# Filter stage of a four-layer graph network: the order of the phases on TensorE and ScalarE within a step

## The chip, the cores and the metric

One core of a Trainium2 chip. The time is device microseconds of one execution of the whole kernel; the kernel before has a median of 6168.8 us in three runs (6163.86 to 6179.82).

## The reference

The kernel computes four graph layers over 50000 nodes with rows of 128 numbers and 25000 edges. Each layer reads `relu(layernorm(x))` and adds its result to `x`. The change lies in the fourth, a continuous-filter convolution: for each edge a filter is computed from its 50 attributes, scaled by a cosine cut-off of its weight, and multiplied onto the projected row of its source node; the products are summed by destination.

```python
h = jnp.maximum(_layernorm(x, axis=-1), 0.0)
x = x + _L3_gnn_ref(h, edge_index, edge_weight, edge_attr_50, ...)

C = 0.5 * (jnp.cos(edge_weight * (jnp.pi / CUTOFF)) + 1.0)
W = _ssp(edge_attr @ mlp_w1 + mlp_b1) @ mlp_w2 + mlp_b2     # _ssp(v) = softplus(v) - log 2
W = W * C[:, None]
h = x @ lin1_w
msg = h[src] * W
agg = jax.ops.segment_sum(msg, dst, num_segments=n_nodes)
out = _ssp(agg @ lin2_w + lin2_b) @ lin_w + lin_b
```

## The kernel before, in words

The program is a chain of stages: a first norm, the sorting of the edges by source and by destination, attention, the node network, the messages and updates of the second layer, the hyperbolic third layer, the filter stage (`filter_messages`, line 2445) and the last update (`last_update`). Each stage has its own buffers and semaphores and ends with a barrier over all engines.

The filter stage works on the edges sorted by destination, in 50 chunks of 512 edges (J = 4 tiles of 128 edges). For each chunk:

- GpSimd gathers 512 rows of the layer's input, by the edges' source, with four indirect DMAs into `rows` (`gather_rows`, line 1305 in the profile, called at 2504; tile `edge_rows`). The ring has R = 4 buffers: chunk c is gathered when `move` of chunk c-4 is done. SyncE loads the chunk's attributes with two DMAs (line 2490), when `turn_attr` of chunk c-4 is done.
- VectorE: `move` (line 2592) subtracts a constant row, `measure` (2598) and `moments` (2607) give mean and variance of each edge's row. ScalarE: `spread_log` (2517) and `spread` (2522) make 1/std by logarithm and exponential. VectorE: `cut` (2613) and `cut_shift` (2618) fold the cosine into scale and bias. ScalarE: `apply` (2558), four activations, makes the normed rows `hin`.
- TensorE: `turn_h` (2663), four transposes of `hin` into bank psH. ScalarE: `take_h` (2532) copies it to `hT`. TensorE: `project_h` (2674), a matmul into psL. ScalarE: `take_rows` (2537) copies it to `hl`.
- TensorE: `turn_attr` (2656), four transposes of the attributes into psA. ScalarE: `take_attr` (2527) copies it to `aT`. TensorE: `project_attr` (2669), a matmul into psV, of which there are two banks. ScalarE: `magnitude` (2542), `decay` (2547), `logarithm` (2552), and VectorE: `soften` (2624), make the shifted softplus; `soften` reads psV too. TensorE: `filt` (2679), a matmul into psW, two banks.
- VectorE: `product` (2631) makes the message from psW and `hl`. TensorE: `back` (2685), four transposes into psR. VectorE: `add` (2637), four links of the running sum by destination, each waiting for the one before.

A profile row of a 128x512 f32 matmul stands for half of one call (two passes), one of 128x128 for one transpose.

Every engine runs its own list of phases with `each_phases` (line 84): step k of an engine runs, in the order of the list, each phase f with lag i for chunk k - i. The list of VectorE, which stays, is

```python
each_phases(dve, n, [(10, add), (8, product), (2, cut), (0, move), (2, cut_shift), (4, soften), (0, measure),
                     (0, moments)], R)
```

The engines take their instructions strictly in this order; between engines there are only semaphores. The waits that the argument speaks of, with the chunk they ask for: `project_attr(c)` waits for `take_attr(c)` and, because psV has two banks, for `soften(c-2)`; `turn_attr(c)` for `take_attr(c-1)` (one bank psA); `turn_h(c)` for `apply(c)` and `take_h(c-1)`; `project_h(c)` for `take_h(c)` and `take_rows(c-1)`; `back(c)` for `product(c)` and the four links of `add(c-1)`; `add(c)` for `back(c)`; `spread_log(c)` for `moments(c)`; `take_attr(c)` for `turn_attr(c)`. The steps run free of one another: no barrier stands between them.

Of the kernel before, what the change touches and what calls it, by code (L numbers as in the profile page):

```python
# [13 lines left out]
R = 4  # L14
# [54 lines left out]
def each(eng, n, body, ring=2, peel=1):  # L69


    front = min(peel * ring, n)
    loops = max((n - front - 1) // ring, 0)
    for c in range(front):
        body(c, c % ring)
    if loops:
        with eng.Fori(peel, peel + loops) as i:
            for u in range(ring):
                body(i * ring + u, u)
    for c in range(front + loops * ring, n):  # L80
        body(c, c % ring)


def each_phases(eng, n, phases, ring=2, counts=None):

    phases = [f if isinstance(f, tuple) else (i, f) for i, f in enumerate(phases)]
    lags = max(i for i, f in phases) + 1
    counts = counts or [n] * len(phases)  # L90

    peel = -(-(lags + ring - 1) // ring)

    def body(c, u):
        for i, f in phases:
            if f is not None and not (isinstance(c, int) and c < i):
                f(c - i, (u - i) % ring)
    each(eng, n, body, ring, peel)
    for c in range(n, max(counts) + lags - 1):
        for (i, f), many in zip(phases, counts):  # L100
            if f is not None and c - i < many:
                f(c - i, (c - i) % ring)
# [2342 lines left out]
def filter_messages(nc, k, s, plan, L3, attr_sorted, out, edges, carry, still_rows):  # L2445
# [4 lines left out]
    with Stage(nc, "edge3") as st:  # L2450
# [23 lines left out]
        n = s.echunks  # L2474
        big = 1.5 * 2.0 ** 23
        with st.run() as block:

            @block.sync
            def _(sp):
                sp.wait_ge(padded, 2)  # L2480
                for dst, src in ((w1[0:NG, :], L3["mlp_w1"][:, :]), (w2[:], L3["mlp_w2"][:, :]), (lin1[:], L3["lin1_w"][:, :]),
                                 (b1[:], column(L3["mlp_b1"])), (b2[:], column(L3["mlp_b2"]))):
                    sp.dma_start(dst, src).then_inc(weights, 16)

                def load(c, u):

                    after(sp, A_ps, c - R + 1)
                    steps = J // AV
                    for i in range(steps):
                        sp.dma_start(attr_in[:, u, i * AV:(i + 1) * AV, 0:NG],  # L2490
                                     attr_sorted[bass.ds((c * steps + i) * P, P), :].rearrange("p (v g) -> p v g", v=AV)
                                     ).then_inc(attr_got[u], 16)
                each(sp, n, load, R)
# [12 lines left out]
            @block.scalar  # L2506
            def _(act):
                act.wait_ge(weights, 80)
                act.wait_ge(turns, 1)

                nc.scalar.activation(cosine[:], phase[:], ACT.Sin, scale=2.0 * math.pi).then_inc(sin_done, 1)
                act.preload_act_table_set(EXP_LN_SET)

                def spread_log(c, u):
                    act.wait_ge(mv_done, c + 1)
                    after(act, scale_done, c)
                    nc.scalar.activation(vlog[:], mv[:, u, :, 1], ACT.Ln, bias=k.eps_col[:]).then_inc(vlog_done, 1)

                def spread(c, u):
                    act.wait_ge(vlog_done, c + 1)  # L2520
                    after(act, cut_done, c - 1)
                    nc.scalar.activation(scale[:, u % 2, :], vlog[:], ACT.Exp, scale=-0.5).then_inc(scale_done, 1)

                def take_attr(c, u):
                    act.wait_ge(A_ps, c + 1)
                    after(act, V_ps, c - 1)
                    nc.scalar.copy(aT[:, u % 2, :], psA[:]).then_inc(A_sb, 1)

                def take_h(c, u):
                    act.wait_ge(H_ps, c + 1)  # L2530
                    after(act, L_ps, c - 1)
                    nc.scalar.copy(hT[:, u % 2, :], psH[:]).then_inc(H_sb, 1)

                def take_rows(c, u):
                    act.wait_ge(L_ps, c + 1)
                    after(act, msg_done, c - 1)
                    nc.scalar.copy(hl[:, u % 2, :], psL[:]).then_inc(L_sb, 1)

                def magnitude(c, u):
                    act.wait_ge(V_ps, c + 1)  # L2540
                    after(act, dec_done, c - 1)
                    nc.scalar.activation(mag[:, u % 2, :], psV[u % 2][:], ACT.Abs, bias=b1[:]).then_inc(mag_done, 1)

                def decay(c, u):
                    act.wait_ge(mag_done, c + 1)
                    after(act, log_done, c - 1)
                    nc.scalar.activation(dec[:, u % 2, :], mag[:, u % 2, :], ACT.Exp, scale=-1.0).then_inc(dec_done, 1)

                def logarithm(c, u):
                    act.wait_ge(dec_done, c + 1)  # L2550
                    after(act, soft_done, c - 1)
                    nc.scalar.activation(log[:, u % 2, :], dec[:, u % 2, :], ACT.Ln, bias=k.half_col[:], scale=0.5).then_inc(log_done, 1)

                def apply(c, u):
                    act.wait_ge(bias_done, c + 1)
                    after(act, H_ps, c - R + 1)
                    for j in range(J):
                        last = nc.scalar.activation(hin[:, u, j, :], moved[:, u, j, :], ACT.Relu, bias=cut_bias[:, u, j:j + 1],
                                                    scale=cut_scale[:, u, j:j + 1])
                    last.then_inc(h_done, 1)  # L2560
                each_phases(act, n, [(1, spread_log), (1, take_attr), (7, take_rows), (3, magnitude), (5, take_h), (3, decay), (1, spread),
                                     (3, apply), (3, logarithm)], R)

            @block.vector
# [81 lines left out]
            @block.tensor  # L2646
            def _(pe):
                pe.wait_ge(weights, 80)
                nc.tensor.matmul(psA[:, 0:1], w2[:], b1[:], start=True, stop=True).then_inc(shift_ps, 1)
                pe.wait_ge(shifted, 2)  # L2650

                def turn_attr(c, u):
                    landed(pe, attr_got, c, u, J // AV)
                    after(pe, A_sb, c)
                    for q in range(J):
                        last = nc.tensor.transpose(psA[:, q * P:(q + 1) * P], attr_in[:, u, q, :], k.ident[:])
                    last.then_inc(A_ps, 1)

                def turn_h(c, u):
                    pe.wait_ge(h_done, c + 1)  # L2660
                    after(pe, H_sb, c)
                    for q in range(J):
                        last = nc.tensor.transpose(psH[:, q * P:(q + 1) * P], hin[:, u, q, :], k.ident[:])
                    last.then_inc(H_ps, 1)

                def project_attr(c, u):
                    pe.wait_ge(A_sb, c + 1)
                    after(pe, soft_done, c - 1)
                    nc.tensor.matmul(psV[u % 2][:], w1[:], aT[:, u % 2, :], start=True, stop=True).then_inc(V_ps, 1)

                def project_h(c, u):
                    pe.wait_ge(H_sb, c + 1)
                    after(pe, L_sb, c)
                    nc.tensor.matmul(psL[:], lin1[:], hT[:, u % 2, :], start=True, stop=True).then_inc(L_ps, 1)

                def filt(c, u):
                    pe.wait_ge(soft_done, c + 1)
                    after(pe, msg_done, c - 1)
                    nc.tensor.matmul(psW[u % 2][:], w2[:], soft[:, u, :], start=True, stop=True).then_inc(W_ps, 1)

                def back(c, u):
                    pe.wait_ge(msg_done, c + 1)
                    after(pe, chain, c * J)
                    for q in range(J):
                        last = nc.tensor.transpose(psR[:, q * D:(q + 1) * D], msg[:, u % 2, q * P:(q + 1) * P], k.ident[:])
                    last.then_inc(R_ps, 1)
                each_phases(pe, n, [(0, turn_attr), (2, project_attr), (4, turn_h), (6, project_h), (7, filt), (9, back)], R)
                pe.wait_ge(chain, n * J)
                nc.tensor.matmul(psA[:, 0:D], plan.carry[:], edges[:, s.T * D:], start=True, stop=True).then_inc(carried, 1)

# [190 lines left out]
```

## Time and profile before

| | us |
|---|---|
| median of 3 runs (lowest, highest) | 6168.8 (6163.86, 6179.82) |
| the profiled execution | 6162.93 |
| its span | 6161.2 |

| engine | busy us in the span | share |
|---|---|---|
| TensorE | 3823.8 | 62% |
| VectorE | 4077.8 | 66% |
| ScalarE | 3160.3 | 51% |
| GpSimd | 2923.6 | 47% |

The shares are means over a dozen stages with different limits. For a change in one stage, the rows of that stage count: find its stretch in the span, then who waits for whom in an even part of it, then one step instruction by instruction. The granted clock is a share of TensorE's full 2.4 GHz; it has two levels, 1.0 and 0.5.

### The profile page before, as it was taken

How to read it: one execution, taken by the hardware profiler on the slowest of the kernel's cores; microseconds unless marked ns; L12 is line 12 of the kernel's file. 1: busy time of each engine (PE TensorE's matmuls, PEld its weight loads, DVE VectorE, ACT ScalarE, POOL GpSimd, SP SyncE). 2: the span in 40 equal slices, each digit the busy share in tenths (PEclk: the TensorE clock that was granted, in tenths of full speed). 3: DMA queues.
4: the chain of work that ended last, by engine and by line, in shares of the span. 5: the costliest groups of instructions: out<-in, count | busy, mean ns of one | idle time of the engine just before them, and what ended most of it. 6: DMA issues, size and time to landing. Idle time of an engine off the chain costs nothing. (4 is left out here: it accounts for less than half of the span.)

```text
span 6161.2 us, 95096 instructions
## 1 busy us (share of the span) xinstructions
PE 3823.8 (62%) x17445; PEld 2440.7 (40%) x17457; DVE 4077.8 (66%) x15964; ACT 3160.3 (51%) x9373; POOL 2923.6 (47%) x2841
## 2 busy tenths in 40 slices
PE   8888403999978856999943467766100043465664
PEld 5535203999964533444421245544100011133332
DVE  7699625999979953222267677778588878544463
ACT  7736302555534633555567555555466655555453
POOL 0026575666643621222200367757777744653257
PEclk9999756999999965999965699888555565677787
DMA  7700011110100037333368789876222233311022
GB/s 262 243 1 1 17 50 36 31 30 30 31 21 1 1 128 230 92 91 91 92 230 294 254 280 287 284 223 186 89 76 75 74 119 106 113 44 36 19 76 69
DMA packets 487168, 679.63 MB, mean 110 GB/s; under 512 B 126008, under 2 KB 260842, under 8 KB 486996
## 3 DMA queue, kind: packets, MB, share of 16 engines
q1 hardware_dynamic: 394452, 529.96, 26.4%
q0 software_dynamic: 92544, 147.98, 8.7%
q14 instruction: 138, 1.13, 0.1%
q8 instruction: 34, 0.56, 0.0%
HBM read 363.70 MB, written 329.33 MB: 112 GB/s over the span
## 5 line engine op out<-in xcount | busy, mean ns | idle before, releaser
L1305 POOL DMA_INDIRECT edge_from_rows<-normed_stream,edge_twice x200 | 213.3, 1067 | 489.1 <-DVE edge_twice L1576 383.5
L1274 ACT ACTIVATE mlp_g<-mlp_psG,mlp_b 128x512 f32<-128x512 f32 x392 | 269.3, 687 | 333.4 <-PE mlp_psG L1250 333.0
L1289 DVE SCALAR_TENSOR_TENSOR mlp_u<-mlp_psU,mlp_b,mlp_t 128x512 f32<-128x512 f32 x98 | 73.6, 751 | 532.5 <-PE mlp_psU L1256 532.5
L1305 POOL DMA_INDIRECT mlp_attr_rows<-in_edge_attr,dst_edge x200 | 199.1, 996 | 469.2 <-DMA attr_sorted<-mlp_attr_rows 429.5
L1084 PE MATMUL attend_psM<-ident,attend_prod 128*128 128x128 f32 x3200 | 390.1, 275 | 0.8 <-DVE attend_prod L1006 0.8
L936 POOL DMA_INDIRECT attend_hs<-normed,attend_gidx x200 | 282.4, 1412 | 221.3 <-ACT attend_gidx L1018 185.7
L1084 PEld LDWEIGHTS attend_psM<-ident,attend_prod 128*128 128x128 f32 x3200 | 382.8, 192 | 3.7 <-DVE attend_prod L1006 1.4
L1250 PE MATMUL mlp_psG<-mlp_t,mlp_w 128*128 128x512 f32 x784 | 355.5, 596 | 14.0 <-ACT mlp_t L1268 14.0
L2397 PE MATMUL fold_psF<-dst_through,ones 128*128 128x1 f32 x2 | 0.6, 348 | 584.2 <-PEq L141 584.2
L1256 PE MATMUL mlp_psU<-mlp_g,mlp_w 128*128 128x512 f32 x784 | 352.3, 592 | 0.0
L1305 POOL DMA_INDIRECT edge_rows<-out,dst_other x200 | 201.8, 1009 | 229.2 <-DVE edge_moved L2592 177.1
L1312 POOL DMA_INDIRECT out<-fold_y,dst_last x200 | 198.3, 992 | 219.2 <-ACT fold_y L2365 168.2
L316 POOL DMA_INDIRECT rec_src<-sort_in_src_outrec,sort_in_src_place x196 | 190.4, 971 | 216.9 <-DVE sort_in_src_outrec L386 177.1
L316 POOL DMA_INDIRECT rec_dst<-sort_in_dst_outrec,sort_in_dst_place x196 | 190.2, 971 | 216.2 <-DVE sort_in_dst_outrec L386 176.3
L1410 PE MATMUL norm_psZ<-ident,norm_z 128*128 128x128 f32 x392 | 109.1, 434 | 246.5 <-ACT norm_z L1396 246.5
L1312 POOL DMA_INDIRECT normed<-update_h,dst_last x200 | 208.7, 1043 | 104.1 <-issue 53.6
L944 POOL DMA_INDIRECT attended<-attend_y,attend_sidx x200 | 218.1, 1090 | 77.3 <-issue 58.2
L963 DVE TENSOR_TENSOR attend_prod<-attend_qvk 128x1024 f32<-128x1024 f32 x200 | 242.8, 1214 | 9.4 <-ACT attend_qvk L1033 9.4
L1006 DVE TENSOR_TENSOR attend_prod<-attend_prob,attend_qvk 128x1024 f32<-128x1024 f32 x200 | 243.4, 1217 | 2.4 <-PE attend_psM L1084 2.2
L1312 POOL DMA_INDIRECT out<-update_y,dst_last x200 | 200.8, 1004 | 85.1 <-issue 60.4
L1305 POOL DMA_INDIRECT edge_rows<-normed_stream,dst_key x200 | 208.0, 1040 | 66.6 <-issue 65.4
L968 DVE TENSOR_REDUCE attend_score<-attend_prod 128x64 f32<-128x1024 f32 x200 | 239.4, 1197 | 0.1
(575 smaller groups left out, 13525.8 us busy)
## 6 DMA issues: line engine op xcount, KB each, us to landing
normed_stream<-norm_xh SPq DMA_DIRECT2D x98, 512.0 KB, 2.9
edge_xh<-normed_stream SPq DMA_DIRECT2D x196, 256.0 KB, 5.8
norm_xin<-in_x SPq DMA_DIRECT2D x194, 256.0 KB, 3.2
own_rows<-edge_rows SPq DMA_DIRECT2D x50, 512.0 KB
update_xh<-own_rows SPq DMA_DIRECT2D x50, 512.0 KB, 3.9
normed<-norm_h SPq DMA_DIRECT2D x98, 256.0 KB, 2.7
attended<-norm_y SPq DMA_DIRECT2D x98, 256.0 KB, 2.7
moments_y<-attended SPq DMA_DIRECT2D x98, 256.0 KB, 4.2
```

Of the source, the lines that this page charges most:

```text
L316: pool.indirect_dma_start(out=rec, out_offset=bass.IndirectOffsetOnAxis(ap=place[:, u:u + 1], axis=0), in_=outrec[:, u, :], in_offset=None ...
L936: pool.indirect_dma_start(out=hs[:, u, :], out_offset=None, in_=H, in_offset=bass.IndirectOffsetOnAxis(ap=gidx[:, u:u + 1], axis=0), bound ...
L944: pool.indirect_dma_start(out=Y, out_offset=bass.IndirectOffsetOnAxis(ap=sidx[:, u:u + 1], axis=0), in_=y[:, u, :], in_offset=None, bounds ...
L963: nc.vector.tensor_tensor(prod[:, u % 2].rearrange("p (h g d) -> p h g d", h=HEADS, g=HEADS), q4, k4, ALU.mult).then_inc(prod_done, 1)
L968: nc.vector.tensor_reduce(score[:, u % (2 * G), :], prod[:, u % 2].rearrange("p (a d) -> p a d", d=DH), AX.X, ALU.add).then_inc(score_done, 1)
L1006: nc.vector.tensor_tensor(prod2[:, u % 2].rearrange("p g (h d) -> p g h d", h=HEADS), p4, v4, ALU.mult).then_inc(mix_done, 1)
L1084: last = nc.tensor.matmul(psM[v][:], prod2[:, v, g, :], k.ident[:], start=g == 0, stop=g == HEADS - 1)
L1250: nc.tensor.matmul(psG[m][:], w1[:, m * P:(m + 1) * P], t[:, u, :], start=True, stop=True).then_inc(G_ps, 1)
L1256: last = nc.tensor.matmul(psU[u % 2][:], w2[:, m, :], g[:, u % 2, m, :], start=m == 0, stop=m == M - 1)
L1274: nc.scalar.activation(g[:, u % 2, m, :], psG[m][:], ACT.Gelu, bias=b1[:, m:m + 1]).then_inc(G_sb, 1)
L1305: pool.indirect_dma_start(out=dst, out_offset=None, in_=table, in_offset=bass.IndirectOffsetOnAxis(ap=idx, axis=0), bounds_check=bound, oo ...
L1312: pool.indirect_dma_start(out=table, out_offset=bass.IndirectOffsetOnAxis(ap=idx, axis=0), in_=src, in_offset=None, bounds_check=bound, oo ...
```

## The change

Two lists of phases are put in another order. The lags of all phases, the waits and the buffers are the same.

```diff
--- before.py
+++ after.py
@@ -2558,7 +2558,7 @@
                         last = nc.scalar.activation(hin[:, u, j, :], moved[:, u, j, :], ACT.Relu, bias=cut_bias[:, u, j:j + 1],
                                                     scale=cut_scale[:, u, j:j + 1])
                     last.then_inc(h_done, 1)
-                each_phases(act, n, [(1, spread_log), (1, take_attr), (7, take_rows), (3, magnitude), (5, take_h), (3, decay), (1, spread),
+                each_phases(act, n, [(5, take_h), (7, take_rows), (1, take_attr), (1, spread_log), (3, magnitude), (3, decay), (1, spread),
                                      (3, apply), (3, logarithm)], R)
 
             @block.vector
@@ -2684,7 +2684,7 @@
                     for q in range(J):
                         last = nc.tensor.transpose(psR[:, q * D:(q + 1) * D], msg[:, u % 2, q * P:(q + 1) * P], k.ident[:])
                     last.then_inc(R_ps, 1)
-                each_phases(pe, n, [(0, turn_attr), (2, project_attr), (4, turn_h), (6, project_h), (7, filt), (9, back)], R)
+                each_phases(pe, n, [(4, turn_h), (6, project_h), (7, filt), (9, back), (2, project_attr), (0, turn_attr)], R)
                 pe.wait_ge(chain, n * J)
                 nc.tensor.matmul(psA[:, 0:D], plan.carry[:], edges[:, s.T * D:], start=True, stop=True).then_inc(carried, 1)
```

TensorE, one step of `filter_messages` with all phases present, just ahead of its loop, before (names: `edge_psV` is written by `project_attr`, `psH` by `turn_h`, `psL` by `project_h`, `psW` by `filt`, `psR` by `back`, `psA` by `turn_attr`):

```order
L2656 MATMUL edge_psA<-ident,edge_attr 128x128 x4
L2669 MATMUL edge_psV<-edge_aT,edge_w 128x512
L2663 MATMUL edge_psH<-ident,edge_hin 128x128 x4
L2674 MATMUL edge_psL<-edge_hT,edge_lin 128x512
L2679 MATMUL edge_psW<-edge_soft,edge_w 128x512
L2685 MATMUL edge_psR<-ident,edge_msg 128x128 x4
```

The same step in the changed kernel:

```order
L2663 MATMUL edge_psH<-ident,edge_hin 128x128 x4
L2674 MATMUL edge_psL<-edge_hT,edge_lin 128x512
L2679 MATMUL edge_psW<-edge_soft,edge_w 128x512
L2685 MATMUL edge_psR<-ident,edge_msg 128x128 x4
L2669 MATMUL edge_psV<-edge_aT,edge_w 128x512
L2656 MATMUL edge_psA<-ident,edge_attr 128x128 x4
```

`turn_attr` and `project_attr` have moved from ahead of the four other groups to behind `back`, and change places: the matmul comes first, the transposes of the next chunk last.

ScalarE, one step at the same place, before (`edge_aT` is `take_attr`, `hl` `take_rows`, `hT` `take_h`, `vlog` `spread_log`, `hin` `apply`):

```order
L2517 ACTIVATE edge_vlog<-edge_mv,eps_col 128x4
L2527 COPY edge_aT<-edge_psA 128x512
L2537 COPY edge_hl<-edge_psL 128x512
L2542 ACTIVATE edge_mag<-edge_psV,edge_b 128x512
L2532 COPY edge_hT<-edge_psH 128x512
L2547 ACTIVATE edge_dec<-edge_mag 128x512
L2522 ACTIVATE edge_scale<-edge_vlog 128x4
L2558 ACTIVATE edge_hin<-edge_moved,edge_cut_bias,edge_cut_scale 128x128 x4
L2552 ACTIVATE edge_log<-edge_dec,half_col 128x512
```

And in the changed kernel:

```order
L2532 COPY edge_hT<-edge_psH 128x512
L2537 COPY edge_hl<-edge_psL 128x512
L2527 COPY edge_aT<-edge_psA 128x512
L2517 ACTIVATE edge_vlog<-edge_mv,eps_col 128x4
L2542 ACTIVATE edge_mag<-edge_psV,edge_b 128x512
L2547 ACTIVATE edge_dec<-edge_mag 128x512
L2522 ACTIVATE edge_scale<-edge_vlog 128x4
L2558 ACTIVATE edge_hin<-edge_moved,edge_cut_bias,edge_cut_scale 128x128 x4
L2552 ACTIVATE edge_log<-edge_dec,half_col 128x512
```

`take_h` has moved from between `magnitude` and `decay` to the head, `take_rows` to second, and `spread_log` from the head to fourth, behind `take_attr`; from `magnitude` on the rest stands as it did.

## Rows read from the trace of the kernel before

**Rows 1.** The tile `edge_moved`, 5340 to 5870 us: durations min/median/max in ns, first and last start.
```profile
L2592 DVE TENSOR_TENSOR edge_moved<-edge_rows,still_rows x50: 682/683/761, 5355.2 to 5813.1; 128x512 f32<-128x512 f32 x50
```

**Rows 2.** Waits, 5440 to 5780 us: us in total, times, longest us.
```profile
POOL edge_rows L1305 <- DVE edge_moved L2592: 175.7, 33, 6.3
DVE edges L2637 <- PE edge_psR L2685: 155.9, 33, 5.5
PE edge_psV L2669 <- DVE edge_soft L2624: 136.5, 33, 4.3
ACT edge_vlog L2517 <- DVE edge_mv L2607: 100.7, 33, 3.6
```

**Rows 3.** Busy time by stretch: PE, PEld, DVE, ACT, POOL, granted clock, DMA share, GB/s.
```profile
5692.00:5702.00 10.00, 5.84 (x18) 3.24 (x18) 4.81 (x20) 5.18 (x12) 3.98 (x4) 0.83 0.15 36
```

**Rows 4.** Timeline of VectorE, 5688 to 5699.5 us: start, us, instruction, [idle before].
```profile
5688.46 0.35 DVE L2637 SCALAR_TENSOR_TENSOR edges<-edges,dst_same,edge_psR 128x128 f32 x1 [4.37 <-PE edge_psR L2685]
...
5692.05 0.74 DVE L2624 SCALAR_TENSOR_TENSOR edge_soft<-edge_psV,edge_less_b,edge_log 128x512 f32<-128x512 f32 x1
...
5693.74 0.38 DVE L2607 BATCH_NORM_AGGREGATE edge_mv<-edge_stats 128x2 f32<-128x6 f32 x4 [0.17 <-DVE edge_stats L2598]
5698.55 0.35 DVE L2637 SCALAR_TENSOR_TENSOR edges<-edges,dst_same,edge_psR 128x128 f32 x1 [4.43 <-PE edge_psR L2685]
```

**Rows 5.** Timeline of TensorE, same stretch.
```profile
5692.84 1.13 PE L2669 MATMUL edge_psV<-edge_aT,edge_w 128*128 128x512 f32 x2 [4.25 <-DVE edge_soft L2624]
...
5697.65 0.60 PE L2685 MATMUL edge_psR<-ident,edge_msg 128*128 128x128 f32 x4
5698.09 0.60 PE L2656 MATMUL edge_psA<-ident,edge_attr 128*128 128x128 f32 x4
```

**Rows 6.** Timeline of VectorE and GpSimd, 5390 to 5399.5 us.
```profile
5391.24 1.00 POOL L1305 DMA_INDIRECT edge_rows<-out,dst_other  x1 [0.30 <-issue]
...
5392.48 0.69 DVE L2592 TENSOR_TENSOR edge_moved<-edge_rows,still_rows 128x512 f32<-128x512 f32 x1 [2.31 <-DMA edge_rows<-out,dst_other]
...
5392.54 1.51 POOL L1305 DMA_INDIRECT edge_rows<-out,dst_other  x1 [0.30 <-issue]
...
5394.35 1.00 POOL L1305 DMA_INDIRECT edge_rows<-out,dst_other  x1 [0.30 <-issue]
...
5398.17 0.69 DVE L2592 TENSOR_TENSOR edge_moved<-edge_rows,still_rows 128x512 f32<-128x512 f32 x1
```

**Rows 7.** Waits of SyncE's queue, 5350 to 5870 us.
```profile
SPq L2490 <- PE edge_psA L2656: 340.1, 45, 9.2
```

**Rows 8.** Timeline of VectorE in the tail, 5820 to 5842 us.
```profile
5821.08 1.50 DVE L2637 SCALAR_TENSOR_TENSOR edges<-edges,dst_same,edge_psR 128x128 f32<-128x128 f32 x4 [5.26 <-PE edge_psR L2685]
...
5841.23 1.11 DVE L2637 SCALAR_TENSOR_TENSOR edges<-edges,dst_same,edge_psR 128x128 f32<-128x128 f32 x3 [6.92 <-PE edge_psR L2685]
```

**Rows 9.** Busy time by microsecond, columns as in rows 3.
```profile
5607.00:5608.00 1.00, 0.00 (x0) 0.00 (x0) 0.64 (x3) 1.00 (x4) 0.00 (x0) 1.00 0.01 1
...
5609.00:5610.00 1.00, 0.00 (x0) 0.00 (x0) 1.00 (x5) 0.00 (x0) 0.00 (x0) 0.50 0.11 22
```

**Rows 10.** Timeline of TensorE, 5406 to 5422 us.
```profile
5407.02 1.10 PE L2669 MATMUL edge_psV<-edge_aT,edge_w 128*128 128x512 f32 x2 [1.90 <-DVE edge_soft L2624]
...
5410.55 0.60 PE L2656 MATMUL edge_psA<-ident,edge_attr 128*128 128x128 f32 x4
5414.59 2.04 PE L2669 MATMUL edge_psV<-edge_aT,edge_w 128*128 128x512 f32 x2 [3.44 <-DVE edge_soft L2624]
5416.43 1.06 PE L2663 MATMUL edge_psH<-ident,edge_hin 128*128 128x128 f32 x4
5417.28 1.91 PE L2674 MATMUL edge_psL<-edge_hT,edge_lin 128*128 128x512 f32 x2
5418.99 1.91 PE L2679 MATMUL edge_psW<-edge_soft,edge_w 128*128 128x512 f32 x2
```

## The prediction

> **What bounds the kernel now.** The change touches one stage only, the filter stage (`filter_messages`), so I looked for the stage first. The row of `move` [rows 1] gives its extent: 50 instructions, one per chunk of 512 edges, starting at 5355.2 us for the first and 5813.1 us for the last. Everything outside it runs the same instructions in the same order between barriers, and I cost it at nothing.
>
> Inside the stage I read the waits of an even stretch, 5440 to 5780 us [rows 2]. Four engines wait for one another in a ring, some 33 times each: GpSimd for VectorE's `move` (175.7 us), VectorE's `add` for TensorE's `back` (155.9 us), TensorE's `project_attr` for VectorE's `soften` (136.5 us), ScalarE's `spread_log` for VectorE's `moments` (100.7 us). No engine is full (in ten of these microseconds TensorE is busy 5.84, ScalarE 5.18, VectorE 4.81, GpSimd 3.98 [rows 3]), so no engine's work is the bound; a loop of waits is.
>
> The timeline of one step shows which. On VectorE [rows 4] an `add` starts at 5688.46, having waited 4.37 us for TensorE; `soften` starts at 5692.05 and takes 0.74; `moments` ends at 5693.74 + 0.38 = 5694.12; and then nothing until the next `add` at 5698.55, 4.43 us later. On TensorE [rows 5] the mirror image: `project_attr` waits 4.25 us, until `soften` ends, and starts at 5692.84; the group then runs through without a wait up to `back` at 5697.65, which ends at 5698.25, and 0.3 us later `add` starts. So the step is VectorE from `add` to the end of `soften` (5692.79 - 5688.46 = 4.33 us) plus TensorE from there to `back` and the hand-over (5698.55 - 5692.79 = 5.76 us) = 10.09 us. The two take turns. The reason stands in TensorE's order: `back`, which wants nothing of this step's `soften`, is queued behind `project_attr`, which does.
>
> Over the stage: the ninth `move` starts at 5398.17 [rows 6], the last at 5813.1 [rows 1], 41 steps in 414.9 us, **10.12 us a step**. The eight steps before took (5398.17 - 5355.2) / 8 = 5.37 us each: there was no `back` yet, and `move` waited for the gathered rows (2.31 us at 5392.48 [rows 6]).
>
> **The change, part by part.** No instruction is added or removed; TensorE's and ScalarE's orders are turned, VectorE's, GpSimd's and SyncE's stay.
>
> *TensorE: `turn_h`, `project_h`, `filt`, `back` first, then `project_attr`, `turn_attr`.* Now the wait for `soften` stands behind `back`. What is queued behind that wait is `turn_attr` and the next step's group; the `back` in that group is needed by VectorE one whole step later. The loop through `soften` still exists, but it closes over two VectorE steps: 5.76 us of TensorE and hand-over, to which comes `turn_attr` (0.44 us from `back` to it [rows 5]), plus 4.33 us = 10.5 us for two steps, 5.3 us each. It stops being the bound. `back` also waits for the `add` of the step before it; that is the first thing VectorE does, and the loop of `add` (1.5 us [rows 8]), `back` (0.6 [rows 5]) and hand-over (0.3) is 2.4 us a step, so nothing.
>
> *ScalarE: `take_h`, `take_rows`, `take_attr`, then `spread_log`.* Before, the whole ScalarE step stood behind `spread_log`, which waits for `moments`. Now the copies that free psH and psL go first. `take_attr` waits for `turn_attr`, now the last thing in TensorE's step, and behind it stand `spread_log` to `logarithm`. This is the wait that the change adds. Its loop: `soften` 0.74, `project_attr` 1.1 to 2.0, `turn_attr` 0.6 to 1.1, at most ScalarE's whole step of 5.2 us [rows 3], back to `soften`: 7.6 to 9.0 us, again over two steps, at most 4.5 each. It costs nothing while a step is longer than that. `decay` now follows `magnitude` directly and must wait it out, about 0.1 us, hidden since ScalarE is busy 5.18 us a step.
>
> *SyncE.* The attribute loads are released by `turn_attr`, three chunks ahead. SyncE stood waiting for it 45 times, 340 us in all [rows 7]: it is early by most of a step, and three steps are left to land in. Nothing.
>
> So what is late next? Each engine's own step:
> - VectorE, `add` to the end of `moments`: 5694.12 - 5688.46 = **5.66 us** [rows 4].
> - TensorE, `project_attr` to the end of `turn_attr`'s slot: 5698.09 + 0.44 - 5692.84 = **5.69 us** at the clock mixture of that step (mean granted clock 0.83, [rows 3]).
> - ScalarE 5.2 us. GpSimd between 5.2 us, four gathers at the 1.30 us from one to the next [rows 6], and the 5.37 us of the first eight steps, in which GpSimd set the pace.
>
> VectorE and TensorE come out alike; I take **5.70 us**. Saved: 41 x (10.12 - 5.70) = 181 us. In the tail two more `add`s follow at the old pace (5821.08 to 5841.23 [rows 8], 20.15 us for two steps); at 5.70 they save 9 us. The first eight steps save nothing. Sum 190 us.
>
> TensorE's price hangs on its clock. In the idle part of a step the granted clock falls from 1.00 at 5607 to 0.50 at 5609, that is from 2.4 to 1.2 GHz, with TensorE idle in both [rows 9], so part of each group now runs cold. All cold, the steps from instruction to instruction are 1.84 (`project_attr`), 0.85 (`turn_h`), 1.71 (`project_h`) [rows 10]; with `filt` as `project_h` and the other transposes as `turn_h`, the whole is 1.84 + 2 x 1.71 + 3 x 0.85 = **7.8 us**. All warm it is 5410.55 + 0.44 - 5407.02 = **4.0 us** [rows 10]. With the idle time gone from 4.3 to under 2 us a step I expect the mixture no colder than now; the rows at 5407 are warm after an idle 1.90 us.
>
> GpSimd's price hangs on VectorE. A gather that starts 0.06 us after a `move` took 1.51 us where its neighbours took 1.00 [rows 6]. In the even stretch GpSimd waits for `move` to end and cannot meet it; with no slack left it can. The Trainium skill, SBUF — State Buffer, section "SBUF: two separate sides", speaks here against the change: VectorE and GpSimd share a port pair as an exclusive lock, and GpSimd cannot write DMA descriptors while VectorE holds it. By that rule each `move` could shut GpSimd out for its whole length; the row agrees with it, at 0.5 us. If every step pays the full `move`, GpSimd needs 4 x 1.30 + 0.68 = 5.88 us; by the rows of the first eight steps, 5.37. I take the second, since those steps had GpSimd running without pause and `move`s among its gathers.
>
> **Rivals.**
> 1. *GpSimd becomes the bound* at 5.88 us. For: the 1.51 us row. Against: the 5.37 us of the first eight steps hold such collisions already. Saved 41 x 4.24 + 8 = 182 us: 5987 us.
> 2. *TensorE stays cold and becomes the bound* at 7.8 us. For: part of each group runs cold today, and the mean granted clock of the step read above is 0.83, not 1 [rows 3]. Against: at 7.8 us a step TensorE would have no idle time left, and it is idle time after which the rows show the clock falling. Saved 41 x 2.32 + 5 = 100 us: 6069 us.
> 3. *The wait only moves*: some wait keeps VectorE at 10.1 us, or the new order doesn't do what it says because `back` is held by something other than its place in the queue. Against: `back` shows no wait of its own where it stands now [rows 5]. 6169 us.
> 4. *Slower*: TensorE and ScalarE lock into turns. `turn_h` is now the head of TensorE's queue and waits for `apply`, near the end of ScalarE's step; `apply` stands behind `take_attr`, which waits for `turn_attr` at the end of TensorE's step. One turn of that costs 5.69 + 5.2 = 10.9 us; a step that long loses 41 x 0.8 = 32 us: 6201 us. It decides only if the turn closes within one step; by the lags it spans two (`turn_attr` of step k-2, `take_attr` and `apply` of ScalarE's step k-1, `turn_h` of step k), so it costs 5.5 us a step, and to lose it would have to reach 20.2.
>
> **The numbers.** The profiled execution took 6162.9 us (span 6161.2); the median of three runs, 6168.8, is 5.9 us above it. 6162.9 - 190 = 5973, and at the median's level **5979 us**.
>
> Chances: forecast 0.72, rival 1 0.08, rival 2 0.13, rival 3 0.04, rival 4 0.03. Low end: GpSimd's 5.37 us saves 41 x 4.75 + 9 = 204 us, 5959 to 5965, and somewhat shorter tail steps, 5953. High end 6045: a step of 7.2 us, TensorE between today's mixture and cold; beyond it lie half of rival 2 and rivals 3 and 4, under 0.15. About 0.3% (18 us) is what a measurement of this kernel can tell from no change: faster 0.93, same 0.04, slower 0.03.
>
> **What would show it.** Right: `move` 5.4 to 6.0 us apart in the even stretch; no wait of `add` for `back` above a few tenths; VectorE busy over 75% there; GpSimd almost without a wait for `move`; TensorE's wait for `soften` under 2 us. A fault in a step: granted clock near 0.5 and `add` waiting 2 us for `back` is rival 2; gathers of 1.5 us in most steps with `move` waiting for DMA is rival 1; `turn_h` waiting for `apply` is rival 4. A step above 7.2 us makes the prediction wrong; so does one below 5.3.

## The result, and the profile after

| | us |
|---|---|
| before, beside the change on the same chip: median (lowest, highest) | 6168.1 (6163.9, 6179.8) |
| changed: median of 4 runs (lowest, highest) | 5974.0 (5971.9, 5977.9) |
| the changed kernel's profiled execution; its span | 5977.9; 5976.1 |

The changed kernel takes 0.9693 of the time before (95% interval 0.9679 to 0.9707), 194 us less. 5979 was predicted.

In the profile after, the stage again comes first: the row of `move`, columns as in [rows 1].

```profile
L2592 DVE TENSOR_TENSOR edge_moved<-edge_rows,still_rows x50: 683/685/766, 5369.3 to 5642.1; 128x512 f32<-128x512 f32 x50
```

The ninth `move` starts at 5411.62 and the last at 5642.06: 41 steps in 230.4 us, **5.62 us a step** where it was 10.12. That saves 41 x 4.50 = 184.5 us. From the last `move` to the end of the last `add` it is now 34.5 us where it was 49.1 (5813.07 to 5862.14): 14.6 us. The first eight steps take 5.29 us each, not 5.37: 0.6 us. Together 199.7 us. Against that the stage began 14.1 us later in this execution, though nothing ahead of it differs: 185.6 us, and the spans differ by 185.1. Over the thirteen profiled executions of this study (of all kernels) the first `move` lies anywhere between 5350 and 5373 us, so this lateness is spread of the runs, not a price of the change; medians of several runs average over it.

The waits of an even stretch, 5440 to 5600 us, columns as in [rows 2]:

```profile
PE edge_psV L2669 <- DVE edge_soft L2624: 39.5, 26, 1.8
POOL edge_rows L1305 <- issue: 34.1, 112, 0.3
...
ACT edge_aT L2527 <- PE edge_psA L2656: 14.6, 24, 1.8
DVE edges L2637 <- DVE edges L2637: 14.3, 78, 0.2
...
DVE edges L2637 <- issue: 3.3, 7, 0.5
POOL edge_rows L1305 <- DVE edge_moved L2592: 2.1, 7, 0.3
```

The ring of [rows 2] is gone. `add` has no wait for `back` any more, nor `spread_log` for `moments`; GpSimd's wait for `move`, 33 times 5.3 us before, is 7 times 0.3. TensorE still waits for `soften`, 1.5 us a time instead of 4.1, but VectorE no longer waits behind it. ScalarE does, 0.6 us a time: `take_attr` waits for `turn_attr`, which stands behind `project_attr` in TensorE's list. That is the wait that the prediction says the change adds; no engine waits for ScalarE in this view, so it costs nothing. The busy times of the same stretch, columns as in [rows 3]:

```profile
5440.00:5600.00 160.00, 120.40 (x504) 68.05 (x503) 131.73 (x474) 144.45 (x337) 123.70 (x119) 0.98 0.28 67
```

ScalarE is busy 144.45 / 160 = 90%, VectorE 82%, GpSimd 77%, TensorE 75%, and the mean granted clock is 0.98. VectorE's share isn't the highest, and GpSimd, with its pauses of "issue" between the gathers (34.1 us), has 157.8 of the 160 us taken up: it fetches ahead, 119 gathers where 28 steps need 112. So shares don't say who sets the pace. The timeline of VectorE shows a candidate, columns as in [rows 4]:

```profile
5532.26 0.35 DVE L2637 SCALAR_TENSOR_TENSOR edges<-edges,dst_same,edge_psR 128x128 f32 x1
5532.79 0.35 DVE L2637 SCALAR_TENSOR_TENSOR edges<-edges,dst_same,edge_psR 128x128 f32 x1 [0.19 <-DVE edges L2637]
...
5534.97 0.68 DVE L2592 TENSOR_TENSOR edge_moved<-edge_rows,still_rows 128x512 f32<-128x512 f32 x1
...
5537.72 0.35 DVE L2637 SCALAR_TENSOR_TENSOR edges<-edges,dst_same,edge_psR 128x128 f32 x1
...
5540.43 0.69 DVE L2592 TENSOR_TENSOR edge_moved<-edge_rows,still_rows 128x512 f32<-128x512 f32 x1
...
5543.69 0.35 DVE L2637 SCALAR_TENSOR_TENSOR edges<-edges,dst_same,edge_psR 128x128 f32 x1 [0.51 <-issue]
...
5545.87 0.75 DVE L2631 SCALAR_TENSOR_TENSOR edge_msg<-edge_psW,edge_b,edge_hl 128x512 f32<-128x512 f32 x1 [0.24 <-PE edge_psW L2679]
...
5546.61 0.69 DVE L2592 TENSOR_TENSOR edge_moved<-edge_rows,still_rows 128x512 f32<-128x512 f32 x1
...
5552.45 0.69 DVE L2592 TENSOR_TENSOR edge_moved<-edge_rows,still_rows 128x512 f32<-128x512 f32 x1
```

From the `add` at 5532.26 to the next at 5537.72, 5.46 us, VectorE has only pauses of 0.17 to 0.19 us between one of its instructions and the one before that it reads from. No other engine holds it. The step after that ends with 0.51 us idle that no other engine's work ends ("issue"), and then `product` starts another 0.24 late; the row puts that down to `filt`, but this chunk's `filt` had ended 5.6 us before. From `move` to `move` the steps are 5.46, 6.18 and 5.84 us here, then 5.47, and the four repeat over the whole even stretch. Four is the number of steps in one turn of the loop that `each_phases` writes. That loop runs VectorE's steps 16 to 47; the steps ahead of it and behind it are written out one by one. The 0.51 us stands ahead of the `add` of steps 20, 24 and so on to 44, the first phase of a new turn, and ahead of no `add` of the written-out steps 10 to 15, 48 and 49. The pauses between the links of `add` belong to the loop too. In a written-out step, 48, all four links fit into one row:

```profile
5639.82 1.47 DVE L2637 SCALAR_TENSOR_TENSOR edges<-edges,dst_same,edge_psR 128x128 f32<-128x128 f32 x4
```

They follow one another there after 0.04 us instead of 0.18, although each reads from the one before as ever, and four take 1.47 us instead of 1.94 (5532.26 to 5534.20). Only the 0.17 us between `measure` and `moments` is the same in both kinds of step. TensorE a little earlier, columns as in [rows 5]:

```profile
5525.22 1.10 PE L2669 MATMUL edge_psV<-edge_aT,edge_w 128*128 128x512 f32 x2 [1.83 <-DVE edge_soft L2624]
...
5526.59 0.60 PE L2663 MATMUL edge_psH<-ident,edge_hin 128*128 128x128 f32 x4
5527.03 1.02 PE L2674 MATMUL edge_psL<-edge_hT,edge_lin 128*128 128x512 f32 x2
...
5528.75 0.60 PE L2685 MATMUL edge_psR<-ident,edge_msg 128*128 128x128 f32 x4
5531.07 1.10 PE L2669 MATMUL edge_psV<-edge_aT,edge_w 128*128 128x512 f32 x2 [1.72 <-DVE edge_soft L2624]
```

One group runs from 5525.22 to the end of `back` at 5529.35, 4.1 us, all of it at the fast durations of [rows 10] (1.10 and 0.60, not 2.04 and 1.06). Then TensorE waits 1.72 us for `soften`: it is early. The `add` that needs this `back` starts at 5532.26, 2.9 us after it ended.

### The profile page after: what moved, and what is told of

It is laid out like the page before. It is cut to its first block and busy times, and to the rows that moved or that the text cites. A ratio compares the mean times of both kernels' runs of the same rounds, so it can differ in the third digit from the quotient of the medians.

```text
span 5976.1 us, 95103 instructions
## 1 busy us (share of the span) xinstructions
PE 3735.4 (63%) x17445; PEld 2398.2 (40%) x17457; DVE 4080.9 (68%) x15964; ACT 3157.9 (53%) x9373; POOL 2931.4 (49%) x2841
## 5 line engine op out<-in xcount | busy, mean ns | idle before, releaser
L810 POOL DMA_INDIRECT sum_rows<-normed,sum_idx x200 | 199.3, 997 | 78.4 <-issue 54.2
```

## The experiments

All are edits of the changed kernel, timed in three groups, each on one chip beside the kernel before, which took 6161.8, 6163.8 and 6165.4 us (e1 to e3 and c1; e4 to e7; c2, e7b and e8). The step in the table is the mean from the 21st to the 45th `move`, 24 steps in the middle of the stage (for the changed kernel 5477.73 to 5615.45 us: 5.74; before, 5517.47 to 5762.94: 10.23).

| kernel | us (lowest to highest, runs) | ratio to before (95%) | 21st and 45th `move` | step us |
|---|---|---|---|---|
| e1_scalar_order_alone | 6162.2 (6153.7 to 6167.6, 10) | 1.0 (0.999 to 1.0009) | 5521.78, 5767.24 | 10.23 |
| e2_tensor_order_alone | 6026.5 (6016.2 to 6038.3, 4) | 0.9779 (0.9759 to 0.9799) | 5499.23, 5663.01 | 6.82 |
| e3_filt_back_first | 5964.3 (5958.4 to 5969.8, 4) | 0.9681 (0.9662 to 0.97) | 5471.14, 5608.82 | 5.74 |
| c1_change_again | 5969.6 (5958.9 to 5977.1, 4) | 0.9696 (0.9679 to 0.9714) | 5459.03, 5596.75 | 5.74 |
| e4_half_stats | 5963.0 (1) | | 5472.67, 5601.23 | 5.36 |
| e5_no_exponential | 5975.1 (1) | | 5478.59, 5616.32 | 5.74 |
| e6_three_gathers | 5963.0 (1) | | 5463.00, 5600.71 | 5.74 |
| e7_links_apart | 5963.2 (5958.1 to 5965.7, 5) | 0.9678 (0.9665 to 0.9692) | 5465.08, 5592.59 | 5.31 |
| c2_change_third | 5971.1 (5968.4 to 5973.8, 5) | 0.9682 (0.9669 to 0.9695) | 5472.24, 5609.98 | 5.74 |
| e7b_links_apart | 5955.1 (5951.6 to 5967.4, 5) | 0.9664 (0.9651 to 0.9678) | 5461.76, 5586.68 | 5.21 |
| e8_links_and_filt_back | 5956.0 (5952.1 to 5963.7, 5) | 0.9659 (0.9646 to 0.9673) | 5473.57, 5599.07 | 5.23 |

### Which of the two orders does it

The change turns two lists; the first two kernels turn one each. e1 keeps ScalarE's new order and puts TensorE's old one back:

```diff
-each_phases(pe, n, [(4, turn_h), (6, project_h), (7, filt), (9, back), (2, project_attr), (0, turn_attr)], R)
+each_phases(pe, n, [(0, turn_attr), (2, project_attr), (4, turn_h), (6, project_h), (7, filt), (9, back)], R)
```

> ScalarE's new order alone, TensorE's order as before. Theory A (the gain is `back` standing ahead of the wait for `soften` in TensorE's queue): the loop of `add` to `soften` on VectorE and `project_attr` to `back` on TensorE is untouched, so `move` stays 10.0 to 10.2 us apart and the time within 10 us of the kernel before (6168). Theory B (copying psH and psL out earlier is worth something by itself): at least 40 us faster.

It takes the time of the kernel before to a thousandth. Its waits, 5440 to 5600 us:

```profile
ACT edge_hT L2532 <- PE edge_psL L2674: 80.4, 16, 5.9
DVE edges L2637 <- PE edge_psR L2685: 72.4, 15, 5.5
```

`add` waits for `back` as it did (4.8 us a time; 4.7 in [rows 2]), and ScalarE still waits 5.0 us a step, only in another place: at `take_h`, the new head of its list, for `project_h` to free the buffer, instead of for `moments` (3.1 us a time [rows 2]) and then for `project_h` at `take_rows` (60.9 us in 34 times in that stretch of the kernel before, 1.8 a time). ScalarE's order alone is worth nothing.

e2 has TensorE's new order and ScalarE's old one:

```diff
-each_phases(act, n, [(5, take_h), (7, take_rows), (1, take_attr), (1, spread_log), (3, magnitude), (3, decay), (1, spread), ...
+each_phases(act, n, [(1, spread_log), (1, take_attr), (7, take_rows), (3, magnitude), (5, take_h), (3, decay), (1, spread), ...
```

> TensorE's new order alone, ScalarE's order as before. Theory A in its plain form (ScalarE's order costs nothing): 5974 within 8 us, a step of 5.6 us. Theory A with a loop that closes in one step: `take_h` then stands on ScalarE behind `take_attr`, `take_rows` and `magnitude`; `take_attr` waits for `turn_attr` at TensorE's end, and TensorE's next `turn_h` waits for `take_h`. Loop: TensorE's group 4.0 us warm to 5.7 us mixed, plus the four ScalarE instructions 2.1 us, plus two hand-overs, 6.4 to 8 us a step: 6005 to 6070 us. Theory B (ScalarE's order brings most): over 6100 us.

It saves 135 us, not the 192 us of the same change beside it. Its waits in the same stretch, and then TensorE's and ScalarE's timelines:

```profile
PE edge_psH L2663 <- ACT edge_hT L2532: 53.3, 23, 2.4
...
ACT edge_aT L2527 <- PE edge_psA L2656: 40.4, 23, 3.0
...
DVE edges L2637 <- PE edge_psR L2685: 32.4, 24, 3.0
```

```profile
5520.51 0.63 PE L2663 MATMUL edge_psH<-ident,edge_hin 128*128 128x128 f32 x4 [2.32 <-ACT edge_hT L2532]
5520.97 1.02 PE L2674 MATMUL edge_psL<-edge_hT,edge_lin 128*128 128x512 f32 x2
...
5526.89 1.10 PE L2663 MATMUL edge_psH<-ident,edge_hin 128*128 128x128 f32 x4 [2.30 <-ACT edge_hT L2532]
5527.78 1.92 PE L2674 MATMUL edge_psL<-edge_hT,edge_lin 128*128 128x512 f32 x2
...
5532.08 0.60 PE L2656 MATMUL edge_psA<-ident,edge_attr 128*128 128x128 f32 x4
```

```profile
5524.70 0.59 ACT L2527 COPY edge_aT<-edge_psA 128x512 f32<-128x512 f32 x1 [1.39 <-PE edge_psA L2656]
...
5526.24 0.60 ACT L2532 COPY edge_hT<-edge_psH 128x512 f32<-128x512 f32 x1
...
5532.72 0.59 ACT L2527 COPY edge_aT<-edge_psA 128x512 f32<-128x512 f32 x1 [2.94 <-PE edge_psA L2656]
```

A loop closes here within one step. `take_attr` starts at 5524.70, as soon as `turn_attr` is through; behind it in ScalarE's list come `take_rows`, `magnitude` and `take_h`, which ends at 5526.84; `turn_h` of TensorE waits for that, 2.30 us, and starts at 5526.89; the group then runs to `turn_attr`, and the next `take_attr` starts at 5532.72. ScalarE and TensorE take turns, as VectorE and TensorE did before. With a warm group one turn is 6.4 us (5520.51 to 5526.89); here the group ran cold (`turn_h` 1.10, `project_h` 1.92) and the turn took 8.02. The cold group comes back in every fourth step: from the 21st `move` on the steps are 8.08, 6.19, 6.40 and 6.62 us, over and over, 6.82 in the mean. In the changed kernel `take_h` stands ahead of `take_attr`, so this loop isn't there: that is what ScalarE's order is for, and it is worth 6026.5 - 5969.6 = 57 us, but only with TensorE's new order.

e3 asks whether it has to be these orders. ScalarE's is the one of the kernel before; on TensorE `filt` and `back` come first, ahead of the wait for `soften`, and the normed rows last, so that `take_h` has time:

```diff
-each_phases(pe, n, [(4, turn_h), (6, project_h), (7, filt), (9, back), (2, project_attr), (0, turn_attr)], R)
+each_phases(pe, n, [(7, filt), (9, back), (0, turn_attr), (2, project_attr), (4, turn_h), (6, project_h)], R)
```

> The least edit: on TensorE only `filt` and `back` go ahead, then `turn_attr`, `project_attr`, `turn_h`, `project_h` as before; ScalarE's order as before. Theory A: `back` no longer stands behind the wait for `soften`, and `turn_h` stands at the end, so that `take_h` has the most of a step: a step of 5.5 to 5.8 us, 5966 to 5985 us, same as the change. Rival (the change needs the normed rows first, the attributes last and ScalarE's order): a step over 6.3 us, over 6005 us.

The same step as the changed kernel's to a hundredth of a us, and the intervals of the two ratios overlap. Its wait for `soften`:

```profile
PE edge_psV L2669 <- DVE edge_soft L2624: 33.5, 27, 1.3
```

It is still there (1.2 us a time) and costs nothing, since `back` stands ahead of it. e1 to e3 together: what counts is that `back` isn't queued behind the wait for `soften` and that no other loop closes within a step. c1 is the changed kernel itself, once more:

> The changed kernel once more, to be compared with the others on the same chip: 5974 within 8 us by every theory, a step of 5.6 us over the last 41 steps.

### What bounds the step now

Each of the next three takes work from one engine. e4 leaves out half of VectorE's `measure`:

```diff
-                    for j in range(J):
+                    for j in range(J // 2):
                         last = nc.vector.bn_stats(stats[:, j, :], moved[:, u, j, :])
...
-                        last = nc.vector.bn_aggr(mv[:, u, j, :], stats[:, j, :])
+                        last = nc.vector.bn_aggr(mv[:, u, j, :], stats[:, j // 2, :])
```

> The changed kernel with two `measure` instructions a step instead of four on VectorE (mean and variance are then those of the first two tiles, used twice). If VectorE's own step is the bound of the changed kernel: two of 0.28 us, less overlap, so `move` 0.3 to 0.5 us closer in the even stretch (5.74 to 5.25 to 5.45), as far as ScalarE (5.2 us) or GpSimd (5.2 to 5.4 us) let it; about 12 us off 5974. If ScalarE or GpSimd is the bound: the step stays within 0.1 us.

The step falls by 0.38 us. e5 leaves out ScalarE's `decay`, and `logarithm` reads what `magnitude` wrote (two waits follow suit, not shown):

```diff
-nc.scalar.activation(log[:, u % 2, :], dec[:, u % 2, :], ACT.Ln, ...
+nc.scalar.activation(log[:, u % 2, :], mag[:, u % 2, :], ACT.Ln, ...
-... (3, magnitude), (3, decay), (1, spread),
+... (3, magnitude), (1, spread),
```

> The changed kernel without ScalarE's `decay` (the exponential is left out of the softplus): ScalarE does 0.6 us less a step. If VectorE is the bound: the step stays within 0.1 us of 5.74 in the even stretch. If ScalarE is, being busy 91% there: 0.4 to 0.6 us less a step, 15 to 25 us off 5974.

The step doesn't move. The busy times from 5440 to 5600 us, of e4 and then of e5, columns as in [rows 3]:

```profile
5440.00:5600.00 160.00, 123.76 (x540) 71.62 (x539) 128.67 (x448) 154.59 (x360) 123.27 (x120) 1.00 0.30 68
```

```profile
5440.00:5600.00 160.00, 121.78 (x504) 69.39 (x504) 131.63 (x476) 127.36 (x309) 123.73 (x120) 0.97 0.29 67
```

In e5 ScalarE's busy time falls from 144.45 to 127.36 us and nothing follows; in e4 it rises to 154.59, 97%, and the step is shorter all the same. ScalarE's 90% was no bound. e6 gathers three tiles of four and reads zeros for the fourth (the zeros and the count of landings that `move` waits for are not shown):

```diff
-                    for q in range(J):
+                    for q in range(J - 1):
                         gather_rows(pool, rows_in[:, c % R, q, :], ...
```

> The changed kernel with three gathers a step instead of four on GpSimd (the fourth tile of each chunk stays zero): GpSimd does 1.3 us less a step. If VectorE is the bound: the step stays within 0.1 us of 5.74 in the even stretch, and only the first steps, which GpSimd paces, get shorter (8 to 16 steps by 0.3 to 1.3 us, 5 to 12 us in all). If GpSimd is the bound: 0.4 us or more less a step throughout, over 20 us off 5974.

```profile
POOL edge_rows L1305 <- DVE edge_moved L2595: 59.3, 28, 2.6
```

GpSimd now waits for `move` (line 2595 there) in every step, 2.1 us, and the step stays at 5.74: GpSimd isn't the bound there. It is in the first eight steps, which fall from 5.29 to 4.19 us each, 9 us in all.

So VectorE's own step is the bound, its instructions and the pauses between them. The pauses between the four links of `add` (three of 0.18 us a step inside the loop) can be filled: e7 puts other phases of VectorE between the links, with all work kept; each link waits for the one before as it did.

```diff
-each_phases(dve, n, [(10, add), (8, product), (2, cut), (0, move), (2, cut_shift), (4, soften), (0, measure),
-                     (0, moments)], R)
+each_phases(dve, n, [(10, link(0)), (8, product), (10, link(1)), (2, cut), (0, move), (10, link(2)), (2, cut_shift),
+                     (4, soften), (10, link(3)), (0, measure), (0, moments)], R)
```

> The changed kernel with the four links of `add` spread over VectorE's step, other work between them, so that the 0.18 us in which each link waits for the one before is used. If VectorE is the bound: 0.3 to 0.5 us less a step, to the 5.2 to 5.4 us of ScalarE and GpSimd; 41 steps, 8 to 18 us off 5974, so 5956 to 5966. If ScalarE or GpSimd is the bound: 5974 within 5 us. Slower if the last link, now late in the step, holds `back` and through it TensorE: TensorE needs 4.0 us warm and has 5.5, so not expected.

The step falls to 5.31 us. Its waits, 5440 to 5600 us:

```profile
POOL edge_rows L1305 <- issue: 36.3, 119, 0.3
...
DVE edge_moved L2592 <- DMA edge_rows<-out,dst_other: 12.6, 26, 1.1
```

Here the likely next bound shows: `move` waits for the gathered rows in nearly every step, and 119 of some 120 gathers follow one another with nothing but their own 0.3 us of "issue" between them. Four of them at 1.30 us are 5.2 us. No run takes gathers away from e7, so this is read from its rows alone. To settle what e7 is worth, it ran again beside the changed kernel (c2) and a version that has e7's links and e3's orders:

> The changed kernel, as the yardstick for the two others on the same chip: 5970 within 8 us.

> The kernel with the links of `add` spread over VectorE's step, on the same chip as the changed kernel. VectorE as the bound of the change: 41 steps of 5.34 instead of 5.62 us, 8 to 14 us less than the changed kernel, intervals apart or nearly so. If only the spread of runs made the difference seen before: within 4 us.

> The links spread, and TensorE with only `filt` and `back` ahead (its other phases and ScalarE's in the order of the kernel before). If GpSimd sets the pace once VectorE is relieved, TensorE's and ScalarE's orders no longer tell: within 5 us of the kernel with the links spread and the change's orders. If the last link, late in the step, delays `back` and so `project_attr` and `turn_h` behind it, and ScalarE's old order passes that on: a step over 5.5 us, 8 us or more slower than that kernel.

e7b is 16 us below c2, where 8 to 14 were expected, and each of its five runs lies below each of c2's five, though the intervals of their ratios to the kernel before overlap. Its median is the lowest here, 0.3% under the change; e8 is within 1 us of it, so the orders of e3 add nothing that can be seen.

## Why the prediction was right, and where it was off

**The loop.** Right: the step was VectorE from `add` to `soften` plus TensorE from `project_attr` to `back`, and it ended because `back` no longer stands behind that wait. e3 shows it with another order, e1 that ScalarE's order without it does nothing.

**The new step.** 5.70 us was predicted for the 41 steps, 5.62 came; in the even middle it is 5.74. That the two lie so close is partly luck: the two terms behind 5.70 were off and partly cancelled, and 5.62 is a mean over steps of two kinds. VectorE's 5.66 was read from a step with a pause of 0.24 us ahead of `product`, which two steps in four have; without it the step is 5.46. To that comes (6.18 - 5.46) + (5.84 - 5.46) = 1.1 us in four steps, 0.51 of it ahead of `add`, which the trace of before couldn't show, since VectorE waited over 4 us ahead of every `add` anyway. The 0.24 and the 0.51 both come with the loop: the steps written out on both sides of it have neither. What in the loop takes the time no run tests. The written-out steps are shorter: the last two take 4.91 us each, with nothing left out, and the first eight of the 41 take 5.1 to 5.9 us, with `move` waiting for the gathered rows in most of them. So 0.83 us of the 5.74 goes with the loop. Part of that was already in the 5.66 that the prediction read off; no experiment takes it apart.

**"VectorE and TensorE come out alike."** Wrong. TensorE's 5.69 us was a price at a granted clock of 0.83; at 0.98 its group takes 4.1. "No colder than now" was too cautious, and TensorE waits for VectorE once in nearly every step. VectorE's step alone bounds, as e4 against e5 and e6 shows.

**The tail.** 9 us predicted, 14.6 measured. The `add`s behind the last `move` now:

```profile
5644.72 1.46 DVE L2637 SCALAR_TENSOR_TENSOR edges<-edges,dst_same,edge_psR 128x128 f32<-128x128 f32 x4
...
5648.26 1.50 DVE L2637 SCALAR_TENSOR_TENSOR edges<-edges,dst_same,edge_psR 128x128 f32<-128x128 f32 x4 [0.36 <-PE edge_psR L2685]
...
5653.37 1.50 DVE L2637 SCALAR_TENSOR_TENSOR edges<-edges,dst_same,edge_psR 128x128 f32<-128x128 f32 x4 [1.89 <-PE edge_psR L2685]
...
5675.05 1.50 DVE L2637 SCALAR_TENSOR_TENSOR edges<-edges,dst_same,edge_psR 128x128 f32<-128x128 f32 x4 [1.34 <-PE edge_psR L2685]
```

From the last `move` to the next `add` it was 8.0 us (5813.07 to 5821.08) and is 2.7: 5.3 us of wait that I had left out of the sum. The two steps that I counted took 20.15 us [rows 8] and take 8.65, not 11.4, since `move` and `measure` no longer stand in them: 11.5 us. The seven `add`s after those come in 21.7 us, where they took 19.4 (5841.23 to 5860.64): 2.3 us lost.

**The sum.** The profile has 199.7 us inside the stage where 190 were forecast; the medians differ by 194. That 5979 lies only 5 us from 5974 is partly luck too: the runs before spread over 16 us and those after over 6.

**ScalarE's order.** The prediction says that the wait which it adds costs nothing, and that held. It gives the order no worth of its own, and there it was incomplete: alone the order is worth nothing (e1), but beside TensorE's new order it keeps 57 us (e2). I looked at the loops that the new order closes and not at those that the old one would have closed under TensorE's new order. Rival 4 had the right kind of loop, TensorE's `turn_h` against `take_attr`, but through `apply`, which is two steps long; through `take_h` of the old order it is one.

**The rivals.** GpSimd as the bound at 5.88: no, e6. A cold TensorE at 7.8: no, 0.98, though e2 shows that a group that starts cold costs 1.6 us of step (8.02 against 6.38). The wait that only moves: that is e1, not the change. How much of the gain is TensorE's warmer clock and how much its place in the order wasn't tried apart.

**The signs named.** VectorE over 75% (82%), no wait of `add` for `back`, GpSimd almost without a wait, TensorE's wait under 2 us (longest 1.8): as said. `move` 5.4 to 6.0 us apart: exceeded by every fourth step, 6.18.

SyncE's part also held: its waits for `turn_attr` fell from 340.1 us [rows 7] to 180.3, as the stage grew shorter, and TensorE never waits for the attributes in the even stretch.

## What to carry to other kernels

Where engines run fixed lists of phases, look in each list for a phase whose own inputs are ready but that stands behind another phase's wait: it can tie two engines into taking turns though neither is full, and moving it ahead takes no extra work. Follow every loop of "waits for" and "stands behind" through all lists at once and count the steps it closes over; one that closes within a step and is longer than any engine's own step is the bound, and undoing it by one list can close another through the other list. The engine with the highest busy share need not be the next bound: take a little work from each and see which one moves the step. And compare a step inside a loop with a written-out one of the same trace: the difference is what the loop costs.

## What the runs showed of the hardware that was not expected

**A gather beside a `move`.** VectorE and GpSimd in the changed kernel, 5527 to 5533 us, columns as in [rows 6]:

```profile
5528.45 1.00 POOL L1305 DMA_INDIRECT edge_rows<-out,dst_other  x1 [0.30 <-issue]
...
5529.50 0.69 DVE L2592 TENSOR_TENSOR edge_moved<-edge_rows,still_rows 128x512 f32<-128x512 f32 x1
5529.75 1.30 POOL L1305 DMA_INDIRECT edge_rows<-out,dst_other  x1 [0.30 <-issue]
...
5531.36 0.99 POOL L1305 DMA_INDIRECT edge_rows<-out,dst_other  x1 [0.30 <-issue]
```

The gather that starts 0.25 us after a `move` takes 1.30 us, its neighbours 1.00; in [rows 6], 0.06 us after, 1.51. The extra time, 0.30 and 0.51, is a little less than what was left of the `move`, 0.44 and 0.63. In the whole stage of the changed kernel, every gather that starts 0.06 to 0.44 us after a `move` is lengthened (24 of them); those that start up to 0.04 us after it, or before it, are not, nor are two that start at 0.60 and 0.67 us. From the 21st to the 45th `move` 18 of 102 gathers are longer than 1.1 us; before, none of 96 in that stretch. The Trainium skill, SBUF — State Buffer, section "SBUF: two separate sides", says that the lock on the port pair which VectorE and GpSimd share is held for the whole of the instruction that came first; these rows agree, but for the gathers up to 0.04 us behind a `move`. It costs no time here: four gathers at 1.30 us leave 0.5 us of a step of 5.74, and in e6, where no gather is longer than 1.00 us from the 21st to the 45th `move`, the step is the same.

**The clock after a pause.** With pauses of 1.3 to 1.8 us in nearly every step TensorE's granted clock is 0.98. In e2, of two groups after pauses of 2.32 and 2.30 us the first started at the fast durations (0.63, 1.02) and the second began at the slow ones (1.10, 1.92). Before, in a pause of 4 us, it fell to 0.50 [rows 9].

**What a loop costs.** VectorE's 0.51 us of "issue" ahead of `add`, once in a turn of the loop, shows only where nothing else makes VectorE wait: e7's trace has it too (0.59). Inside the loop the links of `add` follow one another after 0.18 us and in the written-out steps after 0.04, in the kernel before as in the changed one. A step in the loop takes 5.74 us and the last two written-out ones 4.91, with the same instructions. That the whole loop written out would run at that pace is not shown; GpSimd's four gathers at 1.30 us would allow 5.2.
